# Three graph-attention layers on one core: the next group's maxima spread over 14 chunks instead of 19, and the chunks paired from the second one on

## The diff under test

The 25 maxima of the next group are spread over the first 14 chunks instead of the first 19, so that the transpose follows chunk 14 instead of 19; the limits and the rows follow chunk 17 instead of 21. VectorE takes the larger exponential of chunk 0 alone, and then of chunks 1 and 2, 3 and 4, and so on, where it took 0 and 1, 2 and 3, and chunk 24 alone. ScalarE's waits for free slots of `e` follow from that. The amount of work is the same on every engine.

```diff
--- before.py
+++ after.py
@@ -1218,7 +1218,7 @@
 
 
     GW = GB * P
-    AHEAD, LEAD, E_SLOTS, P_SLOTS = 19, 7, 2, 4
+    AHEAD, LIMITS, LEAD, E_SLOTS, P_SLOTS = 14, 17, 7, 2, 4
     UNITS = (NB + 1) // 2
     with ExitStack() as ctx:
         sb0, sem0 = sb_of(nc, ctx), sem_of(nc, ctx)
@@ -1256,9 +1256,13 @@
 
 
 
+        def unit(g, c):
+
+            return g * UNITS + (c + 1) // 2
+
         def e_slot(g, c):
 
-            return (g * UNITS + c // 2) % E_SLOTS
+            return unit(g, c) % E_SLOTS
 
         def p_slot(g, c):
 
@@ -1334,14 +1338,16 @@
                         act.copy(rrow[:, r, 4, :], one)
                     act.drain().then_inc(s_r, 1)
                     for c in range(NB):
-                        u = g * UNITS + c // 2
-                        if c % 2 == 0 and u >= E_SLOTS:
-                            behind = 2 * E_SLOTS if c else 2 * E_SLOTS - 1
-                            act.wait_ge(s_p, g * NB + (c - behind + 2))
+                        if c == 0 and not first:
+                            act.wait_ge(s_p, g * NB - 2)
+                        elif c == 1 and not first:
+                            act.wait_ge(s_p, g * NB)
+                        elif c % 2 and c >= 3:
+                            act.wait_ge(s_p, g * NB + (c - 2))
                         m = e_slot(g, c)
-                        act.activation(e[:, m, 0, c % 2, :], rrow[:, 0].rearrange("p j n -> p (j n)"), ACT.Exp,
+                        act.activation(e[:, m, 0, (c + 1) % 2, :], rrow[:, 0].rearrange("p j n -> p (j n)"), ACT.Exp,
                                        bias=k.q[:, c:c + 1])
-                        act.activation(e[:, m, 1, c % 2, :], rrow[:, 1].rearrange("p j n -> p (j n)"), ACT.Exp,
+                        act.activation(e[:, m, 1, (c + 1) % 2, :], rrow[:, 1].rearrange("p j n -> p (j n)"), ACT.Exp,
                                        bias=k.q_slope[:, c:c + 1]).then_inc(s_e, 1)
                         if c == 3 and not first and finish == "relu":
                             relus(g - 1)
@@ -1445,11 +1451,11 @@
                 def body(g, first, last):
                     for c in range(NB):
                         m = e_slot(g, c)
-                        if c % 2 == 0:
-                            many = min(2, NB - c)
-                            dve.wait_ge(s_e, g * NB + (c + many))
-                            x = e[:, m, 0, 0:many, :]
-                            dve.tensor_tensor(x, x, e[:, m, 1, 0:many, :], ALU.max).then_inc(s_x, 1)
+                        if c == 0 or c % 2:
+                            of = slice(0, 2) if c else slice(1, 2)
+                            dve.wait_ge(s_e, g * NB + (c + of.stop - of.start))
+                            x = e[:, m, 0, of, :]
+                            dve.tensor_tensor(x, x, e[:, m, 1, of, :], ALU.max).then_inc(s_x, 1)
                         if not last:
                             for n in maxima(g, c):
                                 greatest(g + 1, n)
@@ -1459,8 +1465,8 @@
                             take(g - 1)
                         if g * NB + c >= P_SLOTS:
                             dve.wait_ge(s_pv, g * NB + (c - P_SLOTS + 1))
-                        dve.wait_ge(s_x, g * UNITS + (c // 2 + 1))
-                        dve.scalar_tensor_tensor(p[:, p_slot(g, c)], e[:, m, 0, c % 2, :].rearrange("p (j n) -> p j n", j=GB), 1.0,
+                        dve.wait_ge(s_x, unit(g, c) + 1)
+                        dve.scalar_tensor_tensor(p[:, p_slot(g, c)], e[:, m, 0, (c + 1) % 2, :].rearrange("p (j n) -> p j n", j=GB), 1.0,
                                                  chunk(counts, c), ALU.min, ALU.mult).then_inc(s_p, 1)
                         if 2 <= c < 2 + GB and not first:
                             settle(g - 1, c - 2)
@@ -1470,7 +1476,7 @@
                             factors(0)
                         if c == AHEAD - 1 and not last:
                             dve.drain().then_inc(s_qmax, 1)
-                        if c == AHEAD + 2 and not last:
+                        if c == LIMITS and not last:
                             limits(g + 1)
 
                 dve.drain().then_inc(s_qmax, 1)
```

## What the kernel has to compute

```python
def _L1_gnn_ref(x, Wv, bv, wq, bq, wk, bk, src, dst):
    h = x @ Wv + bv
    q = h @ wq + bq
    k = h @ wk + bk
    e = q[src] + k[dst]
    c = jnp.where(e > 0, e, NEG_SLOPE * e)
    m = jax.ops.segment_max(c, dst, num_segments=n)
    ex = jnp.exp(c - m[dst])
    s = jax.ops.segment_sum(ex, dst, num_segments=n)
    attn = ex / s[dst]
    msg = h[src] * attn[:, None]
    out = jax.ops.segment_sum(msg, dst, num_segments=n)
    return out

def _gat_layer(x, src, dst, n, W, a_src, a_dst, b):      # twice, with a relu behind each
    h = x @ W
    al_s = h @ a_src
    al_d = h @ a_dst
    e = jax.nn.leaky_relu(al_s[src] + al_d[dst], NEG_SLOPE)
    m = jax.ops.segment_max(e, dst, num_segments=n)
    ex = jnp.exp(e - m[dst])
    denom = jax.ops.segment_sum(ex, dst, num_segments=n)
    alpha = ex / denom[dst]
    out = jax.ops.segment_sum(h[src] * alpha[:, None], dst, num_segments=n)
    return out + b
```

## The kernel as it stood

| | |
|---|---|
| time, median of 3 runs | 3200.91 us (3200.7 to 3204.31) |
| profiled execution, its own time | 3200.01 us |
| span in the profile | 3198.4 us |
| TensorE matmul busy | 2784.9 us (87%) |
| VectorE busy | 2420.8 us (76%) |
| ScalarE busy | 1483.1 us (46%) |
| matmuls of the attention (L1516) | 863.7 us busy, 96.3 us idle before them |
| first matmul of one inner group to that of the next, layer 2 | 68.30 us (1436.60 to 1504.90) |
| the same in the first attention of layer 4 | 66.67 us (2588.37 to 2655.04) |
| the same in the second attention of layer 4 | 70.80 us (2910.79 to 2981.59) |

### One profiled run, no edit

One profiled execution on the slowest core, in us unless ns is written; L12 is line 12 of the kernel. 1 busy time (PEld: TensorE's weight loads), 2 busy tenths in 40 slices (PEclk: granted clock), 3 DMA queues, 4 the chain that ended last, 5 costly groups with the idle time before them and its releaser, 6 DMA issues. The chain is left out here.

```text
span 3198.4 us, 53038 instructions
## 1 busy us (share of the span) xinstructions
PE 2784.9 (87%) x14072; PEld 1926.0 (60%) x14073; DVE 2420.8 (76%) x5668; ACT 1483.1 (46%) x2967; POOL 92.7 (3%) x143
## 2 busy tenths in 40 slices
PE   4999999994998999688896979999976999879887
PEld 2544444442665656477784656767655777757775
DVE  5899999995555545789985757777767898588886
ACT  1455555553111111355562225666645665545556
POOL 0000011110000000000000001000000000000001
PEclk9999999997999999889998989999988999989999
DMA  2122334444333333433314521000014342233321
GB/s 70 50 90 92 112 112 132 131 138 147 131 117 118 127 111 110 140 111 117 95 40 147 179 80 28 0 0 0 0 44 138 122 128 73 85 118 121 121 61 41
DMA packets 194056, 302.13 MB, mean 94 GB/s; under 512 B 33372, under 2 KB 170607, under 8 KB 193942
## 3 DMA queue, kind: packets, MB, share of 16 engines
q1 hardware_dynamic: 181014, 251.11, 25.4%
q0 software_dynamic: 12928, 49.65, 4.4%
HBM read 252.71 MB, written 47.98 MB: 94 GB/s over the span
## 5 line engine op out<-in xcount | busy, mean ns | idle before, releaser
L1516 PE MATMUL ps<-h_att,t_p 125*125 125x257 f32 x3750 | 863.7, 389 | 96.3 <-DVE t_p L1463 66.0
L1516 PEld LDWEIGHTS ps<-h_att,t_p 125*125 125x125 f32 x3750 | 703.1, 191 | 249.2 <-DVE t_p L1463 109.7
L1342 ACT ACTIVATE t_e<-t_rrow,q 125x625 f32<-125x625 f32 x375 | 303.5, 809 | 277.4 <-DVE t_p L1463 274.4
L1452 DVE TENSOR_TENSOR t_e<-t_e 125x1250 f32<-125x1250 f32 (+1 forms) x195 | 274.1, 1406 | 70.5 <-ACT t_e L1344 69.1
L1463 DVE SCALAR_TENSOR_TENSOR t_p<-t_e,m_counts 125x625 f32<-125x625 f32 x375 | 298.9, 805 | 27.8 <-PE ps L1516 16.5
L845 PE MATMUL ps<-parts_a,a_ring 125*125 125x512 f16 x1250 | 281.9, 383 | 42.9 <-DVE a_ring L918 42.9
L487 ACT ACTIVATE r_e<-ps 125x512 f32<-125x512 f32 x254 | 152.0, 598 | 324.8 <-PE ps L530 324.8
L1344 ACT ACTIVATE t_e<-t_rrow,q_slope 125x625 f32<-125x625 f32 x375 | 300.2, 801 | 0.0
L425 DVE TENSOR_SCALAR marks<-t_iota,begin,key 125x1050 f16<-125x1050 uint16 x508 | 280.0, 551 | 0.1
L541 PE MATMUL ps<-marks,low_hot 125*128 125x504 f16 x1524 | 273.5, 313 | 0.0
L547 PE MATMUL ps<-r_e,dst_hot 125*42 125x257 f32 x1016 | 272.7, 391 | 0.0
(11 more groups left out here) (275 smaller groups left out, 4275.4 us busy)
## 6 DMA issues: line engine op xcount, KB each, us to landing
a_ring<-a_dram SPq DMA_DIRECT2D x100, 781.2 KB, 4.3
m_masks<-m_dram SPq DMA_DIRECT2D x75, 781.2 KB, 6.0
m_counts<-a_dram SPq DMA_DIRECT2D x75, 781.2 KB, 4.6
ea<-in_eaT SPq DMA_DIRECT2D x255, 125.0 KB, 2.1
a_dram<-a_out POOLq DMA_DIRECT2D x25, 781.2 KB, 3.9
m_dram<-m_out POOLq DMA_DIRECT2D x25, 781.2 KB, 3.9
gi_staged<-in_L_gnn_w SPq DMA_DIRECT2D x10, 512.0 KB, 6.0
xs<-in_x POOLq DMA_DIRECT2D x1, 3125.0 KB, 35.2
```

Of the source, the lines that this page charges most:

```text
L1342: act.activation(e[:, m, 0, c % 2, :], rrow[:, 0].rearrange("p j n -> p (j n)"), ACT.Exp, bias=k.q[:, c:c + 1])
L1452: dve.tensor_tensor(x, x, e[:, m, 1, 0:many, :], ALU.max).then_inc(s_x, 1)
L1516: mm = pe.matmul(k.ps[0:P, j, 0:D + 1], p[:, p_slot(g, c), j, :], k.h[:, c, :], start=(c == 0), stop=(c == NB - 1))
```

## Measured

Run time went up by 0.52%.

The changed kernel took 3218.2 us (median of 5 runs, 3215.16 to 3221.14) where the kernel before took 3200.91 us in the same comparison. The ratio is 1.0052, with a 95% interval of 1.0038 to 1.0067: slower by 17.3 us, a small change but clear of the noise. In the profile the span grew from 3198.4 to 3218.5 us.

The account below looks back on a forecast made before the run. VectorE was to set the pace during maxima, TensorE behind them. Per group 11.1 - 7.0 - 0.3 - 1.3 = +2.5 us, by replay +1.8; 12 x 1.8 = 21 us more, so 3221 us, 3208 to 3231 (8 in 10).

Parts of the forecast that it names:

- first term: VectorE-paced part, take through chunk 18: sheds five chunks at 1.4 us, or 7.0 us, and about 0.3 net.
- The terms of the 0.3: VectorE's part: three maxima instead of two ahead of the take (-0.8), more back to back at about 0.1 each (+0.5).
- second term: TensorE-paced part behind the last maximum: gains five chunks at 2.22 us, or 11.1 us.
- third term: TensorE's idle time until the take: earlier rows save only 1.3 of 2.78 us, as the take must follow chunk 24.
- VectorE's idle time moves from behind the take to in front of it: Group boundary: VectorE ends up idle in front of the take instead of behind it; no size of its own given.
- One and the same +1.8 us for four groups in each of three attentions: Attention groups: the loss per group, first groups included and the last unchanged, 12 x 1.8 = 21 us more.
- a count of chunk starts +1.8: One group: a replay of chunk starts against the periods gave +1.8 us where the sum gave +2.5.
- strongest rival: Group boundary: TensorE's backlog carries over, VectorE's total work sets the period; half the idle back gives 3175 us; faster 0.13.

## Afterwards

### Why the prediction was right: fewer starved chunks were traded for more chunks at TensorE's pace

The forecast was slower, 3221 us; 3218.2 us was measured, 17.3 us more than before. In what follows a group is a pass over 25 chunks, and an inner group is one that is neither the first, nor the last, nor the one ahead of the last. At the start of a group VectorE takes the finished sums of the group before out of PSUM (the take), and TensorE idles ahead of its first matmul until that has begun (the restart). The transpose is TensorE's work on the finished maxima; it divides the group in two.

**The main cause.** In these attentions a group of 25 chunks has two limits, one behind the other. While the next group's maxima are still being formed, VectorE has more to do per chunk than TensorE and TensorE starves. Once they are done, VectorE runs ahead to the end of its four slots and TensorE sets the pace. Moving the same 25 maxima from 19 into 14 chunks doesn't shorten VectorE's work on them; it takes five chunks' other work out of VectorE's part and gives five chunks to TensorE's, where each costs more. In one inner group of the second attention of layer 4, first matmul to transpose shrank by 7.91 us (54.29 to 46.38) and transpose to next first matmul grew by 9.23 us (16.51 to 25.74). The move alone, with the old pairing, took 3223.26 us; moving two of the five chunks back (maxima in 16 chunks, limits and rows two chunks later as well) took 3194.1 us. With limits and rows held at chunk 21 and the new pairing in both, 19 chunks took 3189.2 us and 14 took 3243.9 us: 54.7 us for the density of the maxima alone.

**A second, smaller part of the loss: denser maxima cost VectorE more.** Two maxima side by side cost 0.13 us more than two apart (1.69 us from start to start against 2 x 0.78). Between the take and the transpose an inner group has six such pairs before and ten after: about 0.5 us of its 1.32, an estimate from these starts, as no kernel ran without this extra.

**The change taken apart, one step after another.** From 3200.9 us the new pairing gives -11.7 (3189.2), the denser maxima then +54.7 (3243.9), the early limits and rows then -25.7 (3218.2). The change holds two improvements and one loss that is larger than both together; the loss doesn't come from the pairing or from the limits. The sizes hold for this order only: with the maxima already dense and the limits early, the pairing was worth 5.1 us (3223.26 to 3218.2).

**The forecast's first term, VectorE's part shorter by 7.3 us: somewhat too little.** It had put five chunks without maxima at 1.4 us each, or 7.0 us, and 0.3 net for one maximum more ahead of the take (0.8 less) and for maxima side by side (0.5 more). The measured stretch shrank by 7.91 us. The terms of the 0.3 hold. The 7.0 was too small: the chunks that left VectorE's part took three larger-of-two operations and five products with them, which from start to start are 3 x 1.37 + 5 x 0.72 = 7.7 us, and 8.0 with the 0.3.

**The second term, TensorE's part longer by five chunks at 2.22 us, 11.1 us: nearly right.** The second stretch grew by 9.23 us although the restart in it shrank by 1.61; so the five chunks cost 10.84 us, 2.17 each. The 2.22 was a third of the recorded 6.67 us of three chunks; from start to start three chunks take 6.51 us (2972.68 to 2979.19 after).

**The third term, 1.3 us saved of the restart's 2.78: right in kind, too small.** TensorE's idle time ahead of a group's first matmul fell to 1.17 us. It can't fall to nothing, since VectorE has to take the finished sums out of PSUM first, and that waits for the last matmul. With the denser maxima kept and only limits and rows put back at chunk 21, the restart took 3.60 us. What shrank was VectorE's wait for ScalarE, 4.2 us in one inner group before and 0.8 after. The waits of VectorE in one inner group after (who waited for whom, total us, times, longest):

```profile
DVE t_p L1469 <- PE ps L1522: 2.7, 2, 1.5
DVE t_den L1409 <- PE ps L1522: 1.7, 1, 1.7
DVE t_e L1458 <- ACT t_e L1350: 0.8, 1, 0.8
DVE t_p L1469 <- issue: 0.4, 2, 0.2
```

and the same before:

```profile
DVE t_e L1452 <- ACT t_e L1344: 4.2, 1, 4.2
DVE t_top L1387 <- PE ps L1498: 1.2, 1, 1.2
DVE t_p L1463 <- issue: 0.2, 1, 0.2
```

Both add up to 5.6 us. VectorE's wait was not removed but moved: before, it waited for ScalarE at the group's start, now it waits for TensorE, on slots of p (2.7) and on the take (1.7). The forecast had said that VectorE's idle time moves from behind the take to in front of it. It names only the take and not the slots, and the 4.2 us before stood in front of the take too: they end at 2976.80, and the take begins at 2980.45.

**One and the same +1.8 us for four groups in each of three attentions: the step that missed.** The three terms had given +2.5 us, a count of chunk starts +1.8, and that was used everywhere. An inner group lost 1.32 us; the errors of the three terms, 0.6, 0.3 and 0.3 us, all point the same way and make up the difference to 2.5. A first group lost 0.35 to 0.73, as its first product comes sooner (10.0 us behind its rows instead of 11.5, where the forecast had some 2 us) and it has only 18 maxima left to form. The group ahead of the last lost 2.65 or 2.66 us: the last group has no maxima in front of the take, so its restart was early already (1.45 us before, 1.18 after) and only 0.27 us was saved there; 2.93 us for the five chunks less 0.27 is 2.66. That the total of the three attentions, 17.31 us, came near the forecast 21 (12 x 1.8 is 21.6) is in part luck, as the errors of the groups lie on both sides.

**The forecast's strongest rival, a faster kernel because VectorE's total work sets the time of a group: it didn't come about.** It would have given back VectorE's idle time at the boundary between groups. The same operations ran on VectorE in all kernels, and their times ran from 3189.2 to 3243.9 us; VectorE idled 5.6 us in an inner group before and 5.6 after. TensorE can't carry work over the boundary, since only the first chunk's product stands ahead of the take.

The Trainium skill, "Perfetto Trace Analysis", section "Optimization Strategy" under "Identifying Performance Opportunities", says that a kernel can have several regimes in which the most-contended engine changes, and that interleaving them can help. The trace agrees: VectorE is busy 44.70 of 46.00 us in the group's first stretch and 19.51 of 25.80 in its second, TensorE 37.65 and 24.71. Spreading the maxima from 14 over 16 chunks, with limits and rows two chunks later, mixes the maxima with more of TensorE's chunks and took 24.1 us off.

### What to carry to other kernels

Where background work of one engine is spread over a part of a loop that a second engine otherwise limits, and only a few buffers lie between the two (four slots here), the loop's time is the sum of a part at the first engine's pace and a part at the second's, not the larger of the two totals. Doing that work denser in order to be ready sooner pays only up to the point where its consumer is ready in time; past it, each step moved costs the difference of the two engines' paces (here 10.84 - 7.91 = 2.93 us for five chunks, against 1.61 us saved at the restart). Try the parts of such a change one by one: here the pairing and the earlier rows were worth 11.7 and 25.7 us, and the density that came with them took 54.7. The fastest kernel measured has the new pairing and the maxima in 19 chunks (3189.2 us); with the maxima in 16 it took 3194.1 us, and 17 or 18 weren't run.

### What the runs showed of the hardware

Two maxima back to back cost VectorE more than two apart. In VectorE's timeline of the kernel before:

```profile
2943.10 1.77 DVE L1377 SCALAR_TENSOR_TENSOR m_qmax<-m_masks,q,m_qmax 125x625 f32<-125x625 bf16 x2
2944.79 0.80 DVE L1463 SCALAR_TENSOR_TENSOR t_p<-t_e,m_counts 125x625 f32<-125x625 f32 x1
2945.51 0.87 DVE L1377 SCALAR_TENSOR_TENSOR m_qmax<-m_masks,q,m_qmax 125x625 f32<-125x625 bf16 x1
2946.29 0.81 DVE L1463 SCALAR_TENSOR_TENSOR t_p<-t_e,m_counts 125x625 f32<-125x625 f32 x1
```

From the start of a lone maximum to the start of what follows it is 0.78 us, from that of a pair 1.69 us, so the second of a pair costs 0.91. Each maximum waits by a semaphore for the one before it, whose result it reads, and a product in between would cover that; no run took the wait away, so that it is the cause is argued and not shown. A lone maximum is recorded as 0.87 us long and yet the next operation starts after 0.78: starts, not recorded durations, are what to add up.

The same shows where a product stands directly behind the larger-of-two whose result it reads. With the new pairing alone VectorE's timeline has it 1.55 us behind (2889.09 to 2890.64), while a maximum, which doesn't read that result, starts 1.38 us behind (2898.63 to 2900.01):

```profile
2889.09 1.45 DVE L1458 TENSOR_TENSOR t_e<-t_e 125x1250 f32<-125x1250 f32 x1
2890.64 1.53 DVE L1469 SCALAR_TENSOR_TENSOR t_p<-t_e,m_counts 125x625 f32<-125x625 f32 x2
...
2898.63 1.46 DVE L1458 TENSOR_TENSOR t_e<-t_e 125x1250 f32<-125x1250 f32 x1 [0.53 <-ACT t_e L1350]
2900.01 0.86 DVE L1383 SCALAR_TENSOR_TENSOR m_qmax<-m_masks,q,m_qmax 125x625 f32<-125x625 bf16 x1
```
